# Transposing k and q once per part and spreading them to rows by DMA, in an attention and feed-forward kernel

### What is the reference?

```python
xh = x.reshape(b, t, H, HD).transpose(0, 2, 1, 3)
q_c = xh @ W_DQ.T @ W_UQ.T;  q_c_norm = rms_norm(q_c, q_norm_w)
q = concatenate([q_c_norm, q_c_norm @ W_QR.T])
k_c, v_c = split(xh @ W_DKV.T @ W_UKV.T);  k_c_norm = rms_norm(k_c, k_norm_w)
k = concatenate([k_c_norm, xh @ W_KR.T])
scores = (q @ k.T) * HD ** -0.5
attn = softmax(scores + causal)
out = (attn @ v_c) @ W_O.T
```

### What was edited?

A transpose now covers four heads, each with its high and low part once (4 x 32 rows). ACT copies the results to the compact tiles `kC` and `qC`. SyncE spreads them with eight DMAs each to `kT` (rows high, high, low) and to `qZ` (high, low, high), which is now held for two images. `qT` and `kZ` are gone, and the row of ones beside the keys is written once at the start. The max pass reads `qZ` and `kT` with 48 rows for each head, the two heads of a pair in separate rows of the array, and takes queries in 69 + 128 rows; its mask products come behind the products of two groups. TensorE waits for all spread rows before the first score of the max pass.

```diff
-            q2 = sb0("q2", [P, 2, H, 4, HD], F32R)
-            k2 = sb0("k2", [P, 2, H, 4, HD], F32R)
+            q2 = sb0("q2", [P, 2, H, 2, HD], F32R)
+            k2 = sb0("k2", [P, 2, H, 2, HD], F32R)
...
+            qC = sb0("qC", [P, H // 4, TE], F32R)
+            kC = sb0("kC", [P, H // 4, TE], F32R)
+            kT = sb0("kT", [P, 2, H // 2, TE], F32R)
...
-            qT = sb0("qT", [P, H // 2, TE], F32R)
-            kT = sb0("kT", [P, 2, H // 2, TE], F32R)
-            qZ = sb0("qZ", [P, 2, H // 2, TE], F32R)
-            kZ = sb0("kZ", [P, 2, H // 2, P], F32R)
+            qZ = sb0("qZ", [P, 2, 2, H // 2, TE], F32R)
...
+            def spread_rows(dst, src, whole, high, s):
+                for u in range(4):
+                    v_, c = divmod(u, 2)
+                    for at, rows in ((whole, 2 * HD), (high, HD)):
+                        to, of = c * P // 2 + at, u * 2 * HD
+                        sp.dma_start(dst(slice(to, to + rows), c)[:, v_::2, :].bitcast(F32),
+                                     src[of:of + rows, :, :].bitcast(F32)).then_inc(s, 16)
...
                 if there(n - 1):
-                    for half in range(2):
-                        sp.wait_ge(kT_ready, n * 4 + 2 * half - 2)
-                        pad(kZ, kT[:, par, :, 0:P], slice(4 * half, 4 * half + 4), kZ_loaded[half])
-                    if there(n - 2):
-                        sp.wait_ge(t_done, n * 12 - 12)
-                    else:
-                        sp.wait_ge(qT_ready, n * 4)
-                    pad(qZ, qT, slice(0, H // 2), qZ_loaded)
+                    sp.wait_ge(kC_ready, n * 2)
+                    spread_rows(lambda rows, c: kT[rows, par], kC, HD, 0, k_loaded)
+                    sp.wait_ge(qC_ready, n * 2)
+                    spread_rows(lambda rows, c: qZ[rows, par, c], qC, 0, 2 * HD, q_loaded)
...
-            def scores_first(m, i):
-                b = SBANK[3 * i]
-                bank_free(m, 3 * i)
-                for x_ in range(2):
-                    j = 2 * i + x_
-                    t_.matmul(ps[:, b, x_ * 2 * P:x_ * 2 * P + 2 * P].rearrange("p (a b) -> p a b", b=P),
-                              qT[:, j, 0:P], kZ[:, :, j, :], start=x_ == 0, stop=False)
-                t_.matmul(ps[:, b, :], ident_b[:], mask0[:].rearrange("p a b -> p (a b)"),
-                          start=False, stop=True).then_inc(s_done, 1)
+            def rows_of(c):
+                return slice(c * P // 2, c * P // 2 + 3 * HD)
+            def scores_first(m, par, half):
+                for j in range(4):
+                    for c in range(2):
+                        t_.matmul(ps[:T1, FBANK[half][c], j * E1:j * E1 + E1], qZ[rows_of(c), par, c, 4 * half + j, 0:T1],
+                                  kT[rows_of(c), par, 4 * half + j, 0:E1], start=j == 0, stop=False)
             def scores_halves(m, par, i):
...
+                for j in (2 * i, 2 * i + 1):
                     for c in range(2):
-                        rows = slice(c * P // 2, c * P // 2 + P // 2)
-                        t_.matmul(ps[:T1, SBANK[3 * i + 1 + c], x_ * TE:x_ * TE + TE], qT[rows, j, P:T],
-                                  kT[rows, par, j, :], start=x_ == 0, stop=False)
+                        t_.matmul(ps[:, HBANK[i][c], j % 2 * TE:j % 2 * TE + TE], qZ[rows_of(c), par, c, j, T1:T],
+                                  kT[rows_of(c), par, j, :], start=j % 2 == 0, stop=False)
...
                 if there(m):
-                    pe.wait_ge(qT_ready, n * 4)
-                    pe.wait_ge(kT_ready, n * 4)
-                    pe.wait_ge(kZ_loaded[0], n * 32)
-                    for i in range(2):
-                        scores_first(m, i)
-                    for i in range(2):
-                        scores_halves(m, 1 - r % 2, i)
-                    for i in range(2):
-                        scores_mask(m, i)
+                    pe.wait_ge(k_loaded, n * 128)
+                    pe.wait_ge(q_loaded, n * 128)
...
+                    scores_first(m, par, 0)
...
+                    scores_halves(m, par, 0)
...
+                    scores_halves(m, par, 1)
+                    mask_first(0)
+                    mask_halves(0)
+                    mask_halves(1)
```

More of the change, by code:

```diff
@@ L96, in build @@
         ident_r = sb("ident_r", [P, P], F32R)
-        mask0 = sb("mask0", [P, 4, P], BF16)
-        mask1 = sb("mask1", [P, 2, E1], BF16)
+        mask0 = sb("mask0", [P, 4, E1], BF16)
+        mask1 = sb("mask1", [P, 2, P], BF16)
         rms_eps = sb("rms_eps", [P, 1])
@@ L209, in build @@
         SETS = ((0, 1, 2), (3, 4, 5))
-        SBANK = (6, 7, 0, 1, 2, 3, 1, 0, 2, 3, 1, 5)
-        MAX_OF = (2, 4, 5, 6, 7)
+        FBANK = ((6, 1), (1, 3))
+        HBANK = ((7, 0), (2, 3), (0, 2), (1, 5))
         W = (6, 7)
-        KB = (3, 4, 1, 5)
+        KB, QB = (3, 5), (4, 1)
         HB = (4, 5)
@@ L241, in build @@
         w_tok_loaded = [sem("w_tok_loaded_tiles0_1"), sem("w_tok_loaded_tiles2_5")]
-        s_kz = sem("padded_k_cleared")
+        s_kz = sem("key_and_query_rows_cleared")
+        ones_loaded = sem("ones_beside_the_keys_loaded")
         s_ff = sem("feed_forward_constants")
@@ L283, in build @@
         qk_transposed = sem("qk_transposed")
[L284 to L287, removed]
+        qC_ready = sem("qC_ready")
+        kC_ready = sem("kC_ready")
+        q_loaded = sem("query_rows_loaded")
+        k_loaded = sem("key_rows_loaded")
         s_done = sem("scores_done")
@@ L384, in _ @@
             sp.wait_ge(s_cp, N_CP)
-            sp.wait_ge(s_kz, 1)
-            def pad(dst, src, pairs, s):
+            sp.wait_ge(s_kz, 2)
+            for par in range(2):
                 for c in range(2):
-                    rows = slice(c * P // 2, c * P // 2 + P // 2)
-                    sp.dma_start(dst[rows, c, pairs, :].bitcast(F32), src[rows, pairs, :].bitcast(F32)).then_inc(s, 16)
+                    row = c * P // 2 + 3 * HD
+                    sp.dma_start(kT[row:row + 1, par, :, 0:T].bitcast(F32), p0[0:H // 2, 0, 0, :])\
+                      .then_inc(ones_loaded, 16)
+            def spread_rows(dst, src, whole, high, s):
[5 more added lines that the diff above has]
+                                     src[of:of + rows, :, :].bitcast(F32)).then_inc(s, 16)
             def max_rows(m, half):
                 sp.wait_ge(mxT_ready, m * 2 + half + 1)
-                sp.wait_ge(qZ_loaded, m * 32 + 32)
                 for c in range(2):
                     row = c * P // 2 + 3 * HD
-                    sp.dma_start(qZ[row:row + 1, c, 4 * half:4 * half + 4, 0:T].bitcast(F32),
+                    sp.dma_start(qZ[row:row + 1, m % 2, c, 4 * half:4 * half + 4, 0:T].bitcast(F32),
                                  mxT[c:H // 2:2, half, :].bitcast(F32)).then_inc(mx_loaded[half], 16)
@@ L456, in _ @@
             g.affine_select(out=mask0[:], in_=mask0[:], compare_op=ALU.is_ge, fill=NEG, base=0,
-                            pattern=[[0, 4], [-1, P]], channel_multiplier=1).then_inc(s_cp, 1)
-            g.affine_select(out=mask1[:], in_=mask1[:], compare_op=ALU.is_ge, fill=NEG, base=0,
-                            pattern=[[0, 2], [-1, E1]], channel_multiplier=1).then_inc(s_cp, 1)
+                            pattern=[[0, 4], [-1, E1]], channel_multiplier=1).then_inc(s_cp, 1)
+            g.affine_select(out=mask1[:], in_=mask1[:], compare_op=ALU.is_gt, fill=NEG, base=0,
+                            pattern=[[0, 2], [-1, P]], channel_multiplier=1).then_inc(s_cp, 1)
             g.affine_select(out=sign[:], in_=sign[:], compare_op=ALU.is_ge, fill=-1.0, base=P // 2 - 1,
@@ L467, in _ @@
             g.memset(k2[:].bitcast(F32), 0.0).then_inc(s_cp, 1)
-            pool.wait_ge(s_cp, 19)
-            g.memset(k2[:, :, :, 3, 0:1].bitcast(F32), 1.0).then_inc(s_cp, 1)
+            g.memset(p0[0:H // 2, 0, 0, :], 1.0).then_inc(s_cp, 1)
             def wait(semaphore, value):
@@ L516, in k_low_part @@
                 wait(k_high, m * 2 + t + 1)
-                g.tensor_tensor(k2[:M, t, :, 2, :], qkv[:M, r, t, K, :, 0:HD], k2[:M, t, :, 0, :].bitcast(F32),
+                g.tensor_tensor(k2[:M, t, :, 1, :], qkv[:M, r, t, K, :, 0:HD], k2[:M, t, :, 0, :].bitcast(F32),
                                 ALU.subtract).then_inc(k2_ready, 1)
@@ L578, in step @@
                     norm2((n - 6) // 2)
-            g.memset(qZ[:].bitcast(F32), 0.0)
-            g.memset(kZ[:].bitcast(F32), 0.0).then_inc(s_kz, 1)
+            g.memset(kT[:].bitcast(F32), 0.0).then_inc(s_kz, 1)
+            g.memset(qZ[:].bitcast(F32), 0.0).then_inc(s_kz, 1)
             pool.wait_ge(s_cv, N_CV)
@@ L645, in q_high_part @@
                 act.wait_ge(qk_normed, m * 2 + t + 1)
-                x_ = qkv[:M, r, t, Q, :, 0:HD].rearrange("p h (o d) -> p h o d", o=1)
-                copy(q2[:M, t, :, 0:3:2, :], x_.to_broadcast([M, H, 2, HD])).then_inc(q_high, 1)
+                copy(q2[:M, t, :, 0, :], qkv[:M, r, t, Q, :, 0:HD]).then_inc(q_high, 1)
```

(182 more changed lines are left out.)

8 lines of the change are left out of this document (removed).

### Where does the old version spend its time?

The page is one execution under the profiler, slowest core; times in us unless marked ns, Lnnn a source line. Parts: engine busy times, 40 slices in busy tenths (PEclk is TensorE's granted clock), DMA queues, the critical chain, the costliest instruction groups (busy, mean ns, idle before and its releaser), DMA issues.

```text
span 489.9 us, 11333 instructions; the slowest of 8 cores (485.4 to 489.9 us)
## 1 busy us (share of the span) xinstructions
PE 440.2 (90%) x4016; PEld 369.1 (75%) x4016; DVE 369.5 (75%) x923; ACT 325.1 (66%) x780; POOL 275.3 (56%) x426
## 2 busy tenths in 40 slices
PE   4988899999999999999999999998699889898750
PEld 4987789889898898898988877877588567575420
DVE  4766966979879779798797997687785587178784
ACT  1165778877877788788777887955645665556340
POOL 9456484775957858759668779563661000350042
PEclk9997999999999999999999897889889999999985
DMA  8434252453434524522323314333000000022003
GB/s 229 141 98 106 67 148 46 119 126 81 118 78 114 130 46 120 129 76 69 78 68 79 70 46 110 70 81 75 3 1 1 1 0 1 0 69 66 0 30 104
DMA packets 26721, 36.67 MB, mean 75 GB/s; under 512 B 2264, under 2 KB 22184, under 8 KB 26664
## 3 DMA queue, kind: packets, MB, share of 16 engines
q1 hardware_dynamic: 26664, 35.93, 29.2%
HBM read 11.13 MB, written 3.23 MB: 29 GB/s over the span
## 4 chain that ended last, share of the span: by engine, by line
PE 48%; DVE 22%; ACT 13%; POOL 7%; issue 6%; DMA 2%; SPq 0%; DVEq 0%; POOLq 0%; ACTq 0%
PE ps L1337 13%; PE ps L1747 8%; DVE mx L1028 6%; PE ps L1432 6%; PE ps L1393 5%; PE ps L1763 4%; ACT p L611 4%; DVE mx L1021 4%; DVE hn L956 4%; POOL qkv L511 2%; POOL p L495 2%; POOL qkv L509 2%; DMA w_tok<-in_w_tok 1%; ACT p L615 1%; ACT a L800 1%
## 5 line engine op out<-in xcount | busy, mean ns | idle before, releaser
L1337 PE MATMUL ps<-xb,w_tok 128*128 128x196 f32 x384 | 85.2, 356 | 2.2 <-DMA xb<-in_x 1.9
L596 POOL TENSOR_SCALAR h<-h,fin 128x256 f32<-128x256 f32 (+1 forms) x28 | 19.5, 710 | 90.4 <-DVE fin L1229 90.4
L1337 PEld LDWEIGHTS ps<-xb,w_tok 128*128 128x128 f32 x384 | 65.5, 200 | 2.8 <-issue 2.1
L1028 DVE TENSOR_REDUCE mx<-ps 69x2 f32<-69x396 f32 x128 | 64.7, 552 | 2.5 <-PE ps L1486 2.4
L611 ACT ACTIVATE p<-ps 128x394 f32<-128x394 f32 x128 | 57.5, 511 | 5.9 <-PE ps L1393 5.0
L495 POOL TENSOR_SCALAR_AFFINE_SELECT p<-p 128x512 f32<-128x512 f32 x64 | 43.7, 682 | 27.4 <-ACT p L611 27.4
L1021 DVE TENSOR_REDUCE mx<-ps 128x4 f32<-128x512 f32 x64 | 42.3, 680 | 22.2 <-PE ps L1479 22.2
L509 POOL TENSOR_TENSOR qkv<-qkv,early 128x256 f32<-128x256 f32 (+1 forms) x32 | 23.1, 722 | 59.1 <-DVE qkv L987 59.1
L1393 PE MATMUL ps<-qZ,kT 128*128 128x396 f32 (+1 forms) x256 | 50.9, 341 | 3.2 <-ACT mxT L604 1.2
L1393 PEld LDWEIGHTS ps<-qZ,kT 128*128 128x128 f32 (+1 forms) x256 | 41.8, 187 | 7.6 <-issue 2.4
L1763 PE MATMUL ps<-a,feed 128*128 128x394 f32 x96 | 37.5, 512 | 5.5 <-ACT a L800 5.5
(11 more groups left out here) (200 smaller groups left out, 1210.8 us busy)
## 6 DMA issues: line engine op xcount, KB each, us to landing
qZ<-qT SPq DMA_DIRECT2D x32, 396.0 KB, 5.1
xb<-in_x SPq DMA_DIRECT2D x16, 588.0 KB, 6.3
kZ<-kT SPq DMA_DIRECT2D x64, 128.0 KB, 2.6
out<-h SPq DMA_DIRECT2D x8, 256.0 KB
out<-h SPq DMA_DIRECT2D x8, 138.0 KB
qZ<-mxT SPq DMA_DIRECT2D x64, 3.1 KB
feed<-in_feed SPq DMA_DIRECT2D x1, 582.5 KB, 11.1
w_tok<-in_w_tok SPq DMA_DIRECT2D x1, 512.0 KB, 7.1
```

The costliest lines, as they stand in the source:

```text
L1028: v.tensor_reduce(mx[:T1, 1, 4 * i + c:4 * i + 4:2], ps[:T1, SBANK[3 * i + 1 + c], 0:2 * TE].rearrange("p (a b) -> p a b", b=TE), AX.X, AL ...
L1337: mm = t_.matmul(ps[:, W[ft], 0:NP], w_tok[:, k, ft * P:ft * P + P], xb[:, m % XB, k, :], start=k == 0, stop=k == KT - 1)
```

### How long did it take before?

| | |
|---|---|
| median of 3 runs | 491.29 us |
| the profiled execution's own time | 491.64 us |
| its span, slowest core | 489.9 us (cores 485.4 to 489.9) |
| mean granted TensorE clock of that core | 0.952 |
| busy: PE matmul, PE weight load | 440.2 us (90%), 369.1 us (75%) |
| busy: DVE, ACT, POOL | 369.5, 325.1, 275.3 us |
| chain that ended last | PE 48%, DVE 22%, ACT 13%, POOL 7%, DMA 2% |
| DMA queue | 26,664 packets, 35.93 MB, 29.2% of 16 engines' span |

### What was expected?

TensorE was taken to bound the steady stage, busy 19.35 of 19.58 us. Thirteen steps at 3.5 us more (45 us) and three late ones at 3.5 to 4 made 56 us, 547 in all; predicted 546, between 518 and 570.

### Did it help?

Run time went up by 27.2%.

The changed kernel takes 625.47 us (median of 4 runs, 623.91 to 626.19), beside 491.36 us for the kernel before on the same chip. The ratio is 1.2725, with a 95% interval of 1.2698 to 1.2752: 134 us slower.

A forecast was written before the change was run, and what follows sets the result against it.

The forecast's parts named there:

- the wait: Ahead of the max pass's scores: TensorE stands about 5.4 us for each image until SyncE's 16 transfers have landed.
- the rest of the step behind the wait: From the scores on: the remaining 9.7 us less 0.4 follow, so a step takes 23.1 us, 3.5 more.
- The landing: SyncE's 16 transfers of k and q: last issue at 11.4 us into the step, its landing near 13.8 us.
- The last steps: Three late steps without patch embedding have less work to cover the transfers: 3.5 to 4 us more each.
- What was removed: TensorE's work for each image: 16 fewer transposes of k and q save 1.5 us, the max pass 0.4 us.
- DVE and ACT bound nothing: DVE and ACT, busy 16.17 and 15.78 of 19.58 us, lose copies and reductions, which bound nothing.
- The way to the other side: SyncE's issues overlap or speed up when small; rows land before 8.4 us, kernel near 463 us; chance 0.08 faster.

### Why was the prediction wrong?

The direction was right, and so was the wait: 16 serial issues that TensorE has to sit out. Its price was too low, and the step that failed outright is the rest of the step behind the wait, which was left at its old pace. 546 us was forecast, between 518 and 570, and 625.5 was measured. The sum was +56 us; the spans differ by 132.

**The main cause.** For each image SyncE issues 16 transfers one after another at 0.65 us, 10.4 us in all, and TensorE may not begin the max pass before the last has landed. It stands 6.6 us in a step that had no such wait. With the eight smaller transfers left out, so with half as many issues, the kernel took 530.8 us; with half the bytes and all 16 issues it took 624.2. Over 16 steps the parts up to the scores take 94.8 us more than before, and the parts behind them 36.0 more. The number of issues is the cost, and the volume is not.

**The clock behind the wait: the step that failed.** The prediction let the rest of the step follow at its old pace, 9.7 us less 0.4. In the trace the clock is at 0.50 for 6.45 us behind the standing, and that rest takes 12.3 us. With 72 extra matmuls filling the wait it took 9.4 us at clock 1.00, and the kernel 597.2 us. Against the prediction's rest of the step, 15 such parts measured 42 us more (36.0 us slower, where 6 us of saving had been forecast). With the wait filled the 15 parts took 140.0 us in place of 179.8, so 39.8 of the 42 us are the clock. This is the largest miss.

**The landing: mis-sized.** The last rows were put 13.8 us into the step, with 0.58 us for each issue. Start to start it was 0.65 us: an issue took 0.60, and 0.04 to 0.05 us between two issues had been ignored. The trace of the kernel before had already shown more than 0.58: its first four issues took 0.597 to 0.675 us each and began about 0.7 us apart. The first began at 2.77 us instead of 2.65, and the scores at 14.9. In the longest step, of 16.8 us up to the scores, the first issue came at 3.5 us and one of the 16 took 1.74. Over 16 steps, some with 15 to 16.8 us, the parts up to the scores take 243.0 us where 13.8 each would be 220.8: 22 us.

**The last steps: mis-sized.** The three late steps without embedding were put at 3.5 to 4 us more each. Without embedding the kernel before came to its scores after only 7.2 to 8.3 us, and after the change all wait the same 14.9 us. Taking 13.8 us up to the scores in all 16 steps and 0.4 us off each part behind would have given +67 us in place of +56: 11 us. The three misses, and 1.2 us ahead of the first transpose, make up the 76 us between 56 and 132.

**What was removed: about right.** Half of the transposes were put at 1.5 us; the work ahead of the scores takes 8.31 us where 8.4 was forecast. The max pass was to save 0.4 us; with transfers for the first two images only, the part behind the wait took 9.56 us against 9.66, so 0.1; with the wait filled by extra matmuls it took 9.36, so 0.3. A steady step without transfers took 17.83 us, 1.75 less than before, where 1.9 had been counted. The steps without embedding kept none of it: in that run one of them took 19.92 us against 18.71, at a clock of 0.74 against 0.82.

**DVE and ACT bound nothing: right.** In the slow step they are busy 14.06 and 13.31 of 27.20 us.

**The way to the other side**, that issues overlap or are cheap for small transfers, did not occur: 99 KB and 49.5 KB both take 0.60 us to issue. Its end near 463 us was also summed up wrongly; 16 times 1.9 us from 491.3 give 461. The Trainium skill, page "DMA: Bandwidth & Descriptors", section "Issuing engines are not separate DMA queues", calls the time that the sequencer needs to initiate a DMA usually small relative to the DMA itself. Here it is 0.60 us beside 2.2 us to landing, and 16 in a row are the longest piece of the step, so in this kernel it decides. The same page of the Trainium skill, section "Rules for kernel authors", advises to coalesce many small transfers into a large one. No run here joined transfers; the one that left out eight of the 16 shows what their number costs, 95 of the 134 us.

Left open: the same 16 transfers issued from two engines' queues were not tried, nor were fewer transfers that still bring every row. How much of the 1.75 us would remain in a complete kernel is therefore not measured, nor is what lowers the clock in the steps without embedding.

### What carries over to other kernels?

Count DMA issues on a queue as serial work with a start-to-start time read from the trace, and add them up to the landing that the bottleneck engine waits for; bytes may say nothing. Replacing six transfers by 16 smaller ones can cost more than the matmuls that it saves. When a forecast makes TensorE stand, price what follows at the lower clock as well: here 6.6 us of standing cost 9.5.

### What did the runs show of the hardware?

- An issue on SyncE took 0.59 to 0.66 us at 99, 49.5 and 24.8 KB alike, with rare ones of up to 1.96 us, and start to start 0.65 us. In the changed kernel (99 and 49.5 KB) the rows mostly landed 2.2 to 2.3 us after the issue, and with all transfers halved (49.5 and 24.8 KB) 1.9 to 2.0 us.
- After a stand of 1.4 us, with half of the issues, the clock fell to about half (0.53) for 3.6 us, and it fell 2.2 us after TensorE was at work again. With 56 extra matmuls in the wait, stands of 0.4 to 1.3 us were followed by parts behind the wait of 9.4 us in five steps, and stands of 1.3 to 2.9 us by ones of 10.6 to 11.0 in nine.
- The clock was also lowered where TensorE hardly stood: in a late step of the kernel before, the part up to the scores had it busy 7.44 of 8.06 us, at a granted clock of 0.71.
- 72 matmuls whose results are thrown away made the kernel 28 us faster (597.2 against 625.5), with TensorE's busy time up from 452.0 to 533.4 us: busy share alone does not tell what a step costs.
